# Row projections and layer norms of a two-layer perceiver moved, by row tile, into the Blocks of the stages that follow them

**Profile.** The page is one execution under the profiler, slowest core; times in us unless marked ns, Lnnn a source line. Parts: engine busy times, 40 slices in busy tenths (PEclk is TensorE's granted clock), DMA queues, the critical chain, the costliest instruction groups (busy, mean ns, idle before and its releaser), DMA issues. The chain is left out here.

```text
span 1915.9 us, 32376 instructions
## 1 busy us (share of the span) xinstructions
PE 1717.1 (90%) x10530; PEld 1335.4 (70%) x10530; DVE 1095.4 (57%) x2633; ACT 1115.1 (58%) x2305; POOL 285.3 (15%) x206
## 2 busy tenths in 40 slices
PE   7689999999999999999998989778999999885554
PEld 6468888888888888888874846367777777443222
DVE  3455565556655566655530521467777767438966
ACT  5367777777777777777750410026666666427622
POOL 2000000000000000000000000024555555402900
PEclk9689999999999999999998999889999999985567
DMA  7000000000000000000035041132222222630000
GB/s 272 8 6 4 7 5 3 5 5 5 3 5 5 3 5 5 3 5 3 4 108 213 1 140 69 56 87 62 73 68 73 66 70 65 223 114 1 2 1 11
DMA packets 53762, 89.41 MB, mean 47 GB/s; under 512 B 9489, under 2 KB 19225, under 8 KB 52514
## 3 DMA queue, kind: packets, MB, share of 16 engines
q1 hardware_dynamic: 53090, 87.65, 14.8%
q10 hardware_dynamic: 576, 0.52, 0.1%
HBM read 60.88 MB, written 0.52 MB: 32 GB/s over the span
## 5 line engine op out<-in xcount | busy, mean ns | idle before, releaser
L489 PE MATMUL cross_pc_ps<-layer_ctx_hl,cross_pt_hi 128*128 128x512 f32 x1024 | 371.2, 402 | 1.9 <-DVE cross_pt_lo L641 1.8
L641 DVE TENSOR_TENSOR cross_pt_lo<-cross_t_ps,cross_pt_hi 128x512 fp32r<-128x512 f32 x256 | 165.5, 686 | 333.2 <-ACT cross_pt_hi L584 333.2
L491 PE MATMUL cross_pc_ps<-layer_ctx_hl,cross_pt_lo 128*128 128x256 f32 x1024 | 286.9, 280 | 0.0
L489 PEld LDWEIGHTS cross_pc_ps<-layer_ctx_hl,cross_pt_hi 128*128 128x128 f32 x1024 | 192.4, 188 | 47.7 <-ACT cross_pt_hi L584 2.4
L1848 DVE TENSOR_REDUCE cross_chunk_max<-cross_ps 128x1 f32<-128x512 f32 (+1 forms) x256 | 171.7, 685 | 84.8 <-PE cross_ps L1467 82.8
L491 PEld LDWEIGHTS cross_pc_ps<-layer_ctx_hl,cross_pt_lo 128*128 128x128 f32 x1024 | 193.3, 189 | 3.7
L1606 ACT ACTIVATE cross_probs<-cross_ps 128x512 f32<-128x512 f32 x256 | 145.4, 595 | 83.7 <-PE cross_ps L1497 77.1
L572 ACT ACTIVATE cross_probs<-cross_probs,cross_negmax 128x512 f32<-128x512 f32 x256 | 183.7, 732 | 2.3 <-DVE cross_negmax L663 2.3
L551 ACT ACTIVATE cross_sq_hi<-cross_k_ps 128x512 fp32r<-128x512 f32 x128 | 76.5, 598 | 173.8 <-PE cross_k_ps L448 173.8
L652 DVE CUSTOM_DVE_ANT_0 cross_probs<-cross_s_ps,cross_rrms 128x512 f32<-128x512 f32 x256 | 166.0, 683 | 18.2 <-ACT cross_rrms L564 9.6
L1334 POOL TENSOR_TENSOR cross_halves<-cross_probs 128x512 f32<-128x512 f32 x120 | 153.1, 1305 | 11.4 <-ACT cross_probs L1606 11.4
(11 more groups left out here) (359 smaller groups left out, 3613.8 us busy)
## 6 DMA issues: line engine op xcount, KB each, us to landing
cross_stacks<-cross_k_hi SPq DMA_DIRECT2D x256, 64.0 KB, 2.0
cross_stacks<-cross_k_lo SPq DMA_DIRECT2D x128, 64.0 KB, 2.0
queries_wq<-in_wq SPq DMA_DIRECT2D x4, 1024.0 KB, 8.9
queries_raw<-in_ctxT SPq DMA_DIRECT2D x4, 1024.0 KB, 8.0
queries_raw<-in_ctx SPq DMA_DIRECT2D x4, 1024.0 KB, 5.6
layer_rows_w<-in_wo SPq DMA_DIRECT2D x4, 1024.0 KB, 7.6
layer_wide_w<-in_wq_s SPq DMA_DIRECT2D x4, 1024.0 KB, 13.2
layer_rows_w<-in_wo_s SPq DMA_DIRECT2D x1, 4096.0 KB
```

The lines of the kernel that those rows point to most:

```text
L489: nc.tensor.matmul(pc_ps[:, q, :], pt_hi[:, q, cols], ctx_hl[:, tile, :], start=(tile == 0), stop=False)
L491: last = nc.tensor.matmul(pc_ps[:, q, 0:CD], pt_lo[:, q, cols], ctx_hl[:, tile, 0:CD], start=False, stop=(tile == NT - 1))
L641: nc.vector.tensor_tensor(pt_lo[:, q, :], t_ps[:, q, :], pt_hi[:, q, :].bitcast(F32), ALU.subtract).then_inc(ptlo_done, 1)
```

**Timings so far.**

| what | value |
|---|---|
| time, median of 3 runs | 1917.53 us (1917.0 to 1918.76) |
| the profiled execution | 1917.64 us, span 1915.9 us |
| TensorE matmul busy | 1717.1 us, 90% of the span |
| ScalarE, VectorE busy | 1115.1 us (58%), 1095.4 us (57%) |
| TensorE granted clock, mean | 0.927 of full speed |
| layer-0 cross attention ends, first projection starts | 1001.5 us |
| layer-0 self attention ends, second projection starts | 1112.6 us |
| last matmul of the first feed-forward ends | 1216.1 us |
| projection after layer-1 cross attention starts | 1674.3 us |
| first score matmul of layer-1 self attention | 1702.5 us |

**Computes.**

```python
x = x + L0_xattn(layernorm(x), ctx)   # 16 heads of 128, 4096 keys, then @ Wo
x = x + L0_attn(layernorm(x))         # causal, 16 heads on 4 key heads, then @ Wo.T + bo
x = x + L0_ffn(layernorm(x))          # below
x = x + L1_xattn(layernorm(x), ctx)   # 16 heads of 32, plus 16 own rows (DCA), then @ Wo + bo
x = x + L1_attn(layernorm(x))         # 16 heads of 32, top 64 of the keys, then @ Wo + bo
x = x + L1_ffn(layernorm(x))          # quantised weights and activations, GELU
def layernorm(x): return (x - mean(x)) / sqrt(var(x) + 1e-5)
def L0_ffn(h):
    route = sum(top_k(h @ gate_w, 2))                       # per row
    y = square(relu(h @ up_w)) @ down_w + route * (h @ expert_weight)
    return (y - mean(y)) * rsqrt(var(y) + 1e-5) * ln_gamma + ln_beta
```

**Patch.** The projection Blocks after layer-0 cross attention, layer-0 self attention and layer-1 cross attention go, and so do the norm Blocks 1 to 4. A helper, `RowsAndNorm`, does projection, residual add, norm and transposition by row tile at the start of the next stage's Block: TensorE multiplies all chunks of row tile 0, then all of row tile 1, while VectorE and ScalarE norm tile 0. The order of TensorE after it goes by row tile too (values ahead of keys in layer-0 self attention). In the first feed-forward the loop accumulates row tile 0 alone; the 16 matmuls of row tile 1 come after it, while `ClosingRows` closes tile 0; tile 1 is closed at the start of layer-1 cross attention's Block. That stage's query weights and DCA weights are loaded during the feed-forward, for which its tiles are laid out ahead. The projection after layer-1 cross attention is done at the end of that stage's Block, the first three of its four chunks ahead of the last. The weights of layer-1 self attention are issued at the start of its own Block, values first, and TensorE waits for `small_loaded` ahead of the first value matmul. The downward weights of the feed-forward and the output weights of layer-0 self attention are issued once the rows of the projection before are done.

```diff
+class RowsAndNorm:
...
+    def rows(self, nc, pe, q, attnT, n_k, w, w_loaded, bias_row=None):
+        for k in range(n_k):
+            if q == 0 and k * len(w_loaded) % n_k == 0:
+                pe.wait_ge(*w_loaded[k * len(w_loaded) // n_k])
+            last = nc.tensor.matmul(self.y(q), attnT[:, k, q * P:(q + 1) * P], w[:, k, :], start=(k == 0),
+                                    stop=(k == n_k - 1 and bias_row is None))
+        if bias_row is not None:
+            last = nc.tensor.matmul(self.y(q), self.c["ones"][0:1, :], bias_row, start=False, stop=True)
+        last.then_inc(self.rows_done, 1)
+
+    def add_and_norm(self, nc, dve, q, from_here=True):
+        x = self.c["x"][:, q, :]
+        if from_here:
+            dve.wait_ge(self.rows_done, q + 1)
+        nc.vector.tensor_tensor(x, x, self.y(q), ALU.add).then_inc(self.added, 1)
+        dve.wait_ge(self.added, q + 1)
+        nc.vector.bn_stats(self.stats[:, q, :], x).then_inc(self.stats_done, 1)
+        dve.wait_ge(self.stats_done, q + 1)
+        nc.vector.bn_aggr(self.mv[:, q, :], self.stats[:, q, :]).then_inc(self.moments_done, 1)
+        dve.wait_ge(self.rstd_done, q + 1)
+        nc.vector.tensor_scalar(self.xn[:, q, :], x, self.mv[:, q, 0:1], self.rstd[:, q:q + 1], ALU.subtract,
+                                ALU.mult).then_inc(self.normed, 1)
...
+    def turn(self, nc, pe, q):
+        pe.wait_ge(self.normed, q + 1)
+        for k in range(HC):
+            last = nc.tensor.transpose(self.turned(q)[:, k * P:(k + 1) * P], self.xn[:, q, k * P:(k + 1) * P],
+                                       self.c["ident"][:])
+        last.then_inc(self.transposed, 1)
...
-def self_attention_0(nc, T, c, buffers, load_next):
+def self_attention_0(nc, T, c, buffers):
...
-        layernorm_transposed(nc, c, "norm1", c["x"], xnT, load_wo)
...
+            @block.sync
+            def _(sp):
+                sp.dma_start(c["x"][:], T["x"].rearrange("(t p) n -> p t n", p=P)).then_inc(x_loaded, 16)
+                load_self_attention_0(sp, T, buffers)
+                sp.wait_ge(ahead.rows_done, QT)
+                sp.dma_start(buffers.rows_w[:], T["wo_s0"].rearrange("(h p) n -> p h n", p=P))\
+                  .then_inc(buffers.rows_loaded, 16)
+                sp.dma_start(buffers.bo[:], T["bo_s0"]).then_inc(buffers.rows_loaded, 16)

...
             def _(pe):
+                def values(q):
+                    pe.wait_ge(ahead.copied, q + 1)
+                    for k in range(HC):
+                        last = nc.tensor.matmul(t_ps[:, q, :], xnT[:, k, q * P:(q + 1) * P], wv[:, k, :],
+                                                start=(k == 0), stop=(k == HC - 1))
+                    last.then_inc(v_done, 1)
+
+                for q in range(QT):
+                    ahead.rows(nc, pe, q, attnT, H, buffers.rows_w, [(s, 16) for s in buffers.wo_loaded])
+                pe.wait_ge(wv_loaded, 16)
+                for q in range(QT):
+                    ahead.turn(nc, pe, q)
+                    values(q)
                 pe.wait_ge(wk_loaded, 16)
                 for kh in range(KH):
                     out = s_ps[:, kh // 2, (kh % 2) * S:(kh % 2 + 1) * S]
                     for k in range(HC):
                         last = nc.tensor.matmul(out, wk[:, k, kh * D:(kh + 1) * D], xnT[:, k, :],
                                                 start=(k == 0), stop=(k == HC - 1))
-                last.then_inc(kv_done, 1)
-                pe.wait_ge(wv_loaded, 16)
-                for q in range(QT):
-                    for k in range(HC):
-                        last = nc.tensor.matmul(t_ps[:, q, :], xnT[:, k, q * P:(q + 1) * P], wv[:, k, :],
-                                                start=(k == 0), stop=(k == HC - 1))
-                last.then_inc(kv_done, 1)
+                last.then_inc(k_done, 1)
                 for i in range(H + 4):
...
             def _(dve):
+                dve.wait_ge(x_loaded, 16)
+                for q in range(QT):
+                    ahead.add_and_norm(nc, dve, q)
...
-def feed_forward_0(nc, T, c, buffers, small):
+class ClosingRows:
...
+    def close(self, nc, dve):
+        y, y_ps, gamma = self.rows
+        y, x, mean = y[:, self.q, :], self.c["x"][:, self.q, :], self.mv[:, 0:1]
+        nc.vector.tensor_tensor(y, y, y_ps[:, self.q, :], ALU.add).then_inc(self.steps, 1)
+        dve.wait_ge(self.steps, 1)
+        nc.vector.bn_stats(self.stats, y).then_inc(self.steps, 1)
+        dve.wait_ge(self.steps, 2)
+        nc.vector.bn_aggr(self.mv, self.stats).then_inc(self.moments_done, 1)
+        dve.wait_ge(self.moments_done, 1)
+        nc.vector.scalar_tensor_tensor(y, y, mean, gamma[:], ALU.subtract, ALU.mult).then_inc(self.steps, 1)
+        dve.wait_ge(self.steps, 3)
+        dve.wait_ge(self.rstd_done, 1)
+        nc.vector.scalar_tensor_tensor(x, y, self.rstd, x, ALU.mult, ALU.add).then_inc(self.steps, 1)
+        dve.wait_ge(self.steps, 4)
+        nc.vector.bn_stats(self.stats, x).then_inc(self.steps, 1)
+        dve.wait_ge(self.steps, 5)
+        nc.vector.bn_aggr(self.mv, self.stats).then_inc(self.moments_done, 1)
+        dve.wait_ge(self.rstd_done, 2)
+        nc.vector.tensor_scalar(self.xn, x, mean, self.rstd, ALU.subtract, ALU.mult).then_inc(self.normed, 1)
...
+                sp.wait_ge(ahead.rows_done, QT)
+                for i in range(4):
+                    part = slice(4 * i, 4 * i + 4)
+                    sp.dma_start(down[:, part, :], T["down"].rearrange("(i p) n -> p i n", p=P)[:, part, :])\
+                      .then_inc(down_loaded[i], 16)
+                sp.dma_start(gamma[:], T["gamma"].to_broadcast([P, HID])).then_inc(affine_loaded, 16)
+                sp.dma_start(beta[:], T["beta"].to_broadcast([P, HID])).then_inc(affine_loaded, 16)
+                entry.load(sp, T)

             @block.tensor
             def _(pe):
+                for q in range(QT):
+                    ahead.rows(nc, pe, q, buffers.heads, H, buffers.rows_w, [(buffers.rows_loaded, 32)], buffers.bo[:])
                 pe.wait_ge(small_loaded, 32)
                 for q in range(QT):
+                    ahead.turn(nc, pe, q)
+                    pe.wait_ge(ahead.copied, q + 1)
                     for k in range(HC):
                         nc.tensor.matmul(gate_ps[:, q, :], xnT[:, k, q * P:(q + 1) * P], gate[:, k, :],
...
                             pe.wait_ge(down_loaded[(i - 1) // 4], 16)
                         pe.wait_ge(h_done, i)
-                        for q in range(QT):
-                            last = nc.tensor.matmul(y_ps[:, q, :], hT[:, i - 1, q * P:(q + 1) * P], down[:, i - 1, :],
-                                                    start=(i == 1), stop=(i == NI))
+                        last = nc.tensor.matmul(y_ps[:, 0, :], hT[:, i - 1, 0:P], down[:, i - 1, :],
+                                                start=(i == 1), stop=(i == NI))
                 last.then_inc(y_done, 1)
+                for i in range(NI):
+                    nc.tensor.matmul(y_ps[:, 1, :], hT[:, i, P:S], down[:, i, :], start=(i == 0), stop=(i == NI - 1))

             @block.scalar
             def _(act):
...
+                    if i in (4, 5):
+                        then_wait(nc.vector.tensor_scalar(y[:, i - 4, :], expert_ps[:, i - 4, :],
+                                                          route[:, i - 4:i - 3], None, ALU.mult))
+                    if i == 10:
+                        dve.wait_ge(affine_loaded, 32)
+                        then_wait(nc.vector.tensor_tensor(c["x"][:], c["x"][:], beta[:].unsqueeze(1)
+                                                          .to_broadcast([P, QT, HID]), ALU.add))
                 dve.wait_ge(y_done, 1)
...
-                    then_wait(nc.vector.tensor_scalar(y[:, q, :], y[:, q, :], mv[:, q, 0:1], rstd[:, q:q + 1],
-                                                      ALU.subtract, ALU.mult))
-                for q in range(QT):
-                    then_wait(nc.vector.tensor_tensor(y[:, q, :], y[:, q, :], gamma[:], ALU.mult))
-                for q in range(QT):
-                    then_wait(nc.vector.tensor_tensor(y[:, q, :], y[:, q, :], beta[:], ALU.add))
-                nc.vector.tensor_tensor(c["x"][:], c["x"][:], y[:], ALU.add)
+                closing.close(nc, dve)
+    return rows
...
+            def turn_rows(q):
+                if q == 1:
+                    pe.wait_ge(closing.normed, 1)
+                for k in range(HC):
+                    last = nc.tensor.transpose(ps[:, RING + q, k * P:(k + 1) * P], tiles.xn[:, q, k * P:(k + 1) * P],
+                                               c["ident"][:])
+                last.then_inc(norm_turned, 1)
...
-            project_queries(0)
-            project_queries(1)
+            for q in range(QT):
+                turn_rows(q)
+                project_queries(q)
...
+            pe.wait_ge(exp_done, 8 * N)
+            pe.wait_ge(output.wo_loaded, 16)
```

(134 more changed lines are left out.)

235 lines of the change are left out of this document (89 added, 146 removed).

**Effect.** Run time went down by 1.1%.

The changed kernel took 1895.02 us (1894.67 to 1898.84), against 1917.26 us for the kernel before in the same job: a ratio of 0.9886, 95% interval 0.987 to 0.9902. In a second measurement it took 1897.17 us against 1916.70 us, a ratio of 0.9889 (0.9873 to 0.9906). The profiled execution took 1895.31 us, its span is 1893.6 us.

A forecast was written before the change was run, and what follows sets the result against it. Between stages TensorE bounds nothing: it stands while VectorE and ScalarE norm both row tiles, pays two Block ends and restarts at the lower clock. Seams: 7.5 + 6.5 + 13 - 4 = 23 us saved, giving 1895 us (1886 to 1904, 8 in 10).

The forecast's parts named there:

- First seam: Norm before layer-0 self attention: done by tile, norms hide behind rows and values, the clock holds; 7.5 us saved.
- Second seam: Before the feed-forward: like the seam before layer-0 self attention, with slow first expert matmuls; 6.5 us saved.
- Third seam: Feed-forward to layer-1 cross attention: tile 0 closes behind tile 1's matmuls; 12 us where 25 us stood, 13 us saved.
- Fourth seam: Before layer-1 self attention: later weights, small loads queued behind four of 1 MB; 3 to 5 us lost, counted 4.
- The rival that the Blocks which went are the gain: At the four seams: with seven Blocks put back, the time comes to 1907 us or more; no chance given.
- The rival on which the prediction set its slower outcome: Late downward weights in the feed-forward, self-attention loads costing the search over 20 us: about 1922 us; slower, chance 0.03.

The follow-up runs named there:

- the second record: The changed kernel run again with nothing edited, beside the other runs on the same chip: 1897.17 us (1893.95 to 1900.43).

**Why the prediction was right, and which of its terms were not.**

The main cause of the gain is that TensorE no longer stands at the seams between stages while both row tiles are normed: the norm of one row tile, or its closing (the norm and residual add behind the first feed-forward), now runs beside matmuls that are needed anyway. Three seams gave back 7.7, 5.1 and 13.7 us, 26.5 us in all; the fourth lost 3.9 us. The measured gain was 22.2 us in one measurement (1917.26 to 1895.02 us) and 19.5 us in another (1916.70 to 1897.17 us), where 23 us were forecast. Of the 26.5 us, two edits that put one part of the order back show 7.6 us (rows by tile, first two seams) and 5.3 us (closing by tile, third seam), and five Blocks put back at these seams, as many as went, add 2.2 us of idling. The other 11 us or so no run takes apart; for them the account below is read from the timelines.

- **First seam (ahead of layer-0 self attention), counted at 7.5 us, measured at 7.7 us.** The step was that tile 0's norm hides behind tile 1's rows, tile 1's norm behind tile 0's values, and that the clock holds. It did: TensorE idled 0.69 us at each copy, the granted clock between 1028 and 1036 us was 1.00 (the 2.4 GHz level), and 32 key matmuls took 7.07 us, where 26 had taken 8.69 us. The end of the Block ahead, outside the 7.7 us, took 0.6 us more than before. With the projections of both seams put back to chunk order, and nothing else, the first two seams took 7.6 us more, of which only 3.0 us were bare idling; nearly all the rest were matmuls at a lower clock (granted clock 0.62 in the 9 us behind the idling at either seam). The Trainium skill, in "TensorE: Matmul & The Clock Gate", Part 1, says that TensorE is throttled by default and that activity releases it; these rows agree, 3.70 us for eight value matmuls behind 0.69 us of idling and 6.44 us behind 2.18 and 0.69 us.
- **Second seam (ahead of the first feed-forward), counted at 6.5 us, measured at 5.1 us.** The failed step is that it would be like the first seam, where the clock holds. The idling was as short, but the granted clock was 0.79 between 1132 and 1140 us, and the first eight expert matmuls took 5.38 us (5.63 us before) against 3.68 us for the second eight, so 1.7 us of the lower clock stayed. This term was mis-sized by 1.4 us. Why the clock fell here and not at the first seam is open.
- **Third seam (ahead of layer-1 cross attention), counted at 13 us, measured at 13.7 us.** The step was that one tile's closing goes behind the other's matmuls and that the weight load hides behind the second closing. From the last matmul to the first query norm it is 11.2 us where it was 24.9 us, with 12 us foretold: 1.0 us of Block end, 5.2 us to close tile 1 and 5.0 us of preparation, counted at 1, 6 and 5 us. With the matmuls of both tiles interleaved again it was 16.5 us: 5.3 us of the gain are tile 0's closing behind tile 1's 13.90 us of matmuls. The other 8.4 us no run takes apart. By the timelines the 3.56 us of waiting for the key weights are among them; the norm Block with its turning and copies and a shorter chain of operations would be the rest, which is argued and not shown.
- **Fourth seam (ahead of layer-1 self attention), counted at 4 us lost, measured at 3.9 us.** The step was that TensorE would wait for small loads queued behind 4 MB. It waited 11.02 us for the last of them; with the four small loads issued first the wait was 3.51 us and the kernel 7.0 us shorter from its first projection matmul on (888.0 against 895.0 us). The top-64 search, foretold to start 8 us later, started 8.5 us later behind the last sum, and it did have slack: VectorE's wait for ScalarE at its end fell from 5.45 to 0.76 us, so 3.9 us were left. The Trainium skill, in "DMA: Bandwidth & Descriptors", Queues, rings and completion order, says that a DMA engine consumes the descriptors of a ring in order; the trace agrees: the 8 KB of the prefix keys, issued at 1659.79 us, let TensorE go at 1669.91 us, 0.5 us after the last weight load of 1 MB, issued at 1657.24 us, had landed 12.2 us behind its issue.
- **Two terms that the sum had not.** Layer-1 cross attention, hardly edited past its entry, took 433.0 us in place of 429.5 us, and again 433.1 us in the second record. Of these 3.5 us, 1.1 us are lost at its start and 2.9 us in its last 43 us, and 0.5 us are won between. In the last 10 us the granted clock was 0.84 where it had been 1.00, and TensorE's waits over the end of the stage were the same. Why the clock falls there is open. Against that, the first record of the changed kernel ended layer-0 cross attention 3.5 us earlier than the record of the kernel before, in unchanged code, and the second record 1.5 us later than it: that is chance of the execution. The two cancelled in the first measurement, so the total came out closer (1895.02 against 1895 us) than the terms deserve: that closeness is luck. Without the chance the change is worth some 19 us: 914.4 us against 895.0 us from the first projection matmul on, less the 0.6 us of the Block end ahead of it.
- **The rival that the Blocks which went are the gain** falls: seven put back, each with a memset alone, cost 3.0 us by the times and 3.4 us by the records.
- **The rival on which the prediction set its slower outcome**, that the early loads collide, at 1922 us, did not come about. The feed-forward from its first upward to its last matmul took 55.6 us in place of 55.3 us, so its downward weights were not late, and the fourth seam lost 3.9 us and not 20 us. How the 1922 us add up, the prediction does not say.

**What to carry to other kernels.**

Where a chain on VectorE and ScalarE stands between two stretches of matmuls, order the matmuls by row tile, so that one tile's chain runs beside the other's matmuls, and begin the next stage's work in the same Block; the clock that stays up can be worth more than the idling, here 4.6 us beside 3.0 us at two seams. When a stage's loads move to the start of the stage that uses them, issue the small ones that something waits for ahead of the large ones. Compare traces stretch by stretch from landmarks of both: here two records of one program differed by 5.1 us before the edited code had begun to run.

**What the runs showed that was not expected.**

- The first head of layer-0 cross attention, the same code in all records, ended (its row sums were complete) between 167.0 and 173.1 us, by when the granted clock rose: at 167.0 to 168.1 us in the three records with a granted clock of 0.79 or more between 55 and 65 us, at 171.0 to 173.1 us in the five with 0.50 to 0.67. The Trainium skill's page "TensorE: Matmul & The Clock Gate", Part 1, says that the count of slow matmuls at a kernel's start differs from run to run; these records agree, and the spread is over a quarter of what the change gained.
- The end of layer-0 self attention, the same code in the changed kernel and in its edits, took one of two lengths from its first query matmul to the second projection: 59.5 us with a granted clock of 0.79 in 8 us near its end, 58.3 us (without the idling of added Blocks) with 1.00. Putting the rows of both tiles together, or adding Blocks, ahead of it moved it from the first to the second. An edit at a seam thus changes the time of a stage behind it that it does not touch.
- With a tile of four bytes per partition allocated ahead of nearly all others, and used only far later, each head of layer-0 cross attention was 56.73 us long in place of 56.46 us, in fourteen heads alike; without it the heads took 56.46 us again. That the moved addresses do it is argued, and which operand would be sensitive to its address was not tried.
- A Block with a single short memset costs some 0.4 us between TensorE's last and next instruction. Behind two of them eight expert matmuls took 1.3 us more, at a lower clock; behind two others eight value matmuls took the same 3.70 us as without.
